# A mixture-of-experts stage with 78 blocks of two 128-row units instead of 92 blocks of 256 rows of one pair

### What does this kernel compute?

```
logits = ln(t) @ router_w + router_b            # 8 experts
top_w, sel = top_k(logits, 2); top_w = softmax(top_w)
for each of the two experts e of a token:
    gate, up = split(ln(t) @ Wgu[e] + bgu[e])    # 128 -> 2 x 256
    out = ((up + 1) * gate * sigmoid(1.702 * gate)) @ Wd[e] + bd[e]   # 256 -> 128
    t += top_w[e] * out
```

### Which lines change?

A block still has 256 rows, but they are now two units of 128 rows. Regions are counted in units, and a block takes two units that follow one another in the list of all units, whatever their pairs are; if the second is of another pair, it needs other weights. The bound is 156 units, 78 blocks. The first unit's operands come from the packed weight tile `weights` by registers as before. The second unit's weights (1664 fp16 numbers in each of 128 partitions, 416 KB, an expert's `w1`, `w2` and `b2`) are copied for every step by a DMA from `weights` to one of 8 places of a ring, `e_fed`, at addresses that TensorE knows without registers. SP issues these copies: after the two loads of rows of block n (one for each unit) come the two copies for block n-2, each once the step 8 before has left its place of the ring (`y_psum`). TensorE waits for a copy at the head of `inner`. `inner` does 24 matmuls of 128 columns instead of 12 of 256, `outer` the same 14 as before. The tables are of twice as many columns (units instead of blocks, and a second set of words). The rows of nobody are 128 behind each pair instead of 256.

On TensorE, one step of `inner` in the middle of the stage before: ISA is a register instruction or a wait, `w_hl` is the tile `w1_hl`, `e_xt` is x transposed.

The diff, cut to its core:

```diff
-BLOCK = 256
-REGION = B * TOK + BLOCK
-BLOCKS = 92
+UNIT = 128
+BLOCK = 2 * UNIT
+REGION = B * TOK + UNIT
+BLOCKS = 78
 TURN = 8
-TURNS = 2 * BLOCKS // TURN
+LOOPS = (2 * BLOCKS // TURN - 1) // 2
 SLOTS = 8
 BEHIND = 4
-WORDS = TURNS + 1
+WORDS = 2 * BLOCKS // TURN + 2
+LEAD = 2
...
+W1, W2, WB = 4 * I, 4 * C, C
...
-    put(1, "next_pair", np.tile(packed[1:] - packed[:-1], (P, 5)))
-    looked = (TURN * r[:, None] - BEHIND) // 2 + np.arange(5)[None, :]
-    put(1, "block_no", np.concatenate([looked, r[:, None]], 1) * 1.0)
-    put(1, "block_row", r[:, None] * float(BLOCK))
+    put(1, "next_pair", np.tile(packed[1:] - packed[:-1], (P, 10)))
+    looked = 2 * ((TURN * r[:, None] - BEHIND) // 2 + np.arange(5)[None, :])
+    put(1, "unit_no", np.concatenate([looked, looked + 1, 2 * r[:, None], 2 * r[:, None] + 1], 1) * 1.0)
+    put(1, "unit_row", np.stack([2 * r, 2 * r + 1], 1) * float(UNIT))
...
+def weight_parts(packed):
+
+    return (packed[:, :, 0:W1].rearrange("p e (l i) -> p e l i", l=2),
+            packed[:, :, W1:W1 + W2].rearrange("p e (l q c) -> p e l q c", l=2, q=2),
+            packed[:, :, W1 + W2:W1 + W2 + WB])
...
-                row = eng.value_load(ffn["tail_i"][0:1, g:g + 1], min_val=g * REGION, max_val=(g + 1) * REGION - BLOCK)
-                eng.dma_start(rows_dram[bass.ds(row, BLOCK)].rearrange("(n p) w -> p n w", p=P), ffn["nobody"][:]).then_inc(s.nobody_in, 16)
+                row = eng.value_load(ffn["tail_i"][0:1, g:g + 1], min_val=g * REGION, max_val=(g + 1) * REGION - UNIT)
+                eng.dma_start(rows_dram[bass.ds(row, UNIT)], ffn["nobody"][:]).then_inc(s.nobody_in, 16)
...
-            step(v.tensor_scalar(cnti[:], cnt[:], float(BLOCK - 1), None, ALU.add))
-            step(v.tensor_scalar(cnti[:], cnti[:], BLOCK.bit_length() - 1, None, ALU.arith_shift_right))
+            step(v.tensor_scalar(cnti[:], cnt[:], float(UNIT - 1), None, ALU.add))
+            step(v.tensor_scalar(cnti[:], cnti[:], UNIT.bit_length() - 1, None, ALU.arith_shift_right))
...
+        fed = sb("e_fed", [P, TURN, W1 + W2 + WB], F16)
...
             def load(n, slot, rounds):
 
-                row = sp.value_load(ffn["first_i"][0:1, n:n + 1] if isinstance(n, int) else ffn["first_i"][0:1, bass.ds(n, 1)],
-                                    min_val=0, max_val=G * REGION)
                 need(sp, r_out[slot], 32 * rounds)
-                sp.dma_start(xg[:, slot], rows_dram[bass.ds(row, BLOCK)].rearrange("(n p) w -> p n w", p=P)).then_inc(x_in[slot], 16)
-            for n in range(SLOTS):
-                load(n, n, 0)
+                for half in range(2):
+                    row = sp.value_load(ffn["first_i"][0:1, half, at(n)], min_val=0, max_val=G * REGION)
+                    sp.dma_start(xg[:, slot, half], rows_dram[bass.ds(row, UNIT)]).then_inc(x_in[slot], 16)
+
+            def second_words(turn):
+
+                return sp.value_load(ffn["word_i"][0:1, 1, at(turn)], min_val=0, max_val=64 ** 5 - 1)
+
+            def second_weights(k, ring, word, digit):
+
+                e = (word // 8 ** (digit + 1 - 2 * (digit % 2))) % 8
+                need(sp, s.y_psum, k - TURN + 1)
+                sp.dma_start(fed[:, ring:ring + 1], ffn["weights"][:, bass.ds(e, 1)]).then_inc(fed_in[ring], 16)
+
+            def eight(m, first, last, loads):
+
+                word = None
+                for i in range(first, last):
+                    if i < loads:
+                        load(SLOTS * m + i, i, m)
+                    if i < LEAD and isinstance(m, int) and m == 0:
+                        continue
+                    turn = 0 if i < 5 else 1
+                    if word is None or i == 5:
+                        word = second_words(2 * m + turn)
+                    for u in range(2):
+                        far = 2 * (i - LEAD) + u
+                        second_weights(2 * SLOTS * m + far, far % TURN, word, far - TURN * turn + BEHIND)
+            eight(0, 0, SLOTS, SLOTS)
             with sp.Fori(1, BLOCKS // SLOTS) as m:
-                for i in range(SLOTS):
-                    load(SLOTS * m + i, i, m)
-            for n in range(BLOCKS // SLOTS * SLOTS, BLOCKS):
-                load(n, n % SLOTS, n // SLOTS)
+                eight(m, 0, SLOTS, SLOTS)
+            for m in range(BLOCKS // SLOTS, -(-(BLOCKS + LEAD) // SLOTS)):
+                eight(m, 0, min(SLOTS, BLOCKS + LEAD - SLOTS * m), BLOCKS - SLOTS * m)
...
-                x2 = [xt[:, slot % 2, l, :] for l in range(2)]
+                pe.wait_ge(fed_in[j], 16 * (2 * rounds + slot // 4) + 16)
                 for bank, part, free, psum in ((2, 0, s.act_done, s.g_psum), (4, 2, s.hid_done, s.u_psum)):
                     need(pe, free, k - 1)
                     for q in range(2):
                         at = (part + q) * P
-                        o = ps[:, bank + i, q * BLOCK:(q + 1) * BLOCK]
-                        hi, lo = (w1_hl[:, bass.ds(e, 1), l, at:at + P].rearrange("p o c -> p (o c)") for l in range(2))
-                        t.matmul(o, hi, x2[0], start=True, stop=False)
-                        t.matmul(o, hi, x2[1], start=False, stop=False)
-                        last = t.matmul(o, lo, x2[0], start=False, stop=True)
+                        for half in range(2):
+                            x2 = [xt[:, slot % 2, l, half * P:(half + 1) * P] for l in range(2)]
+                            o = ps[:, bank + i, q * BLOCK + half * P:q * BLOCK + (half + 1) * P]
+                            if half:
+                                hi, lo = (w1_fed[:, j, l, at:at + P] for l in range(2))
+                            else:
+                                hi, lo = (w1_hl[:, bass.ds(e, 1), l, at:at + P].rearrange("p o c -> p (o c)") for l in range(2))
+                            t.matmul(o, hi, x2[0], start=True, stop=False)
+                            t.matmul(o, hi, x2[1], start=False, stop=False)
+                            last = t.matmul(o, lo, x2[0], start=False, stop=True)
...
-                    t.matmul(o, ones16[:], b2_hl[:, bass.ds(e, 1), :].rearrange("p o c -> p (o c)"), start=True, stop=False)
+                    bias = b2_fed[:, j, :] if half else b2_hl[:, bass.ds(e, 1), :].rearrange("p o c -> p (o c)")
+                    t.matmul(o, ones16[:], bias, start=True, stop=False)
                     for q in range(2):
                         hi, lo = (hid_hl[:, i, l, q, half * P:(half + 1) * P] for l in range(2))
-                        whi, wlo = (w2_hl[:, bass.ds(e, 1), l, q, :].rearrange("p o c -> p (o c)") for l in range(2))
+                        if half:
+                            whi, wlo = (w2_fed[:, j, l, q, :] for l in range(2))
+                        else:
+                            whi, wlo = (w2_hl[:, bass.ds(e, 1), l, q, :].rearrange("p o c -> p (o c)") for l in range(2))
...
-            "w1_hl": sb("w1_hl", [P, E, 2, 2 * I], F16),
-            "w2_hl": sb("w2_hl", [P, E, 2, 2, C], F16), "b2_hl": sb("b2_hl", [P, E, C], F16),
-            "tail_i": sb("tail_i", [P, G], I32), "first_i": sb("first_i", [1, BLOCKS], I32), "word_i": sb("word_i", [1, WORDS], I32),
-            "nobody": sb("nobody", [P, 2, ROW]),
+            "weights": sb("weights", [P, E, W1 + W2 + WB], F16),
+            "tail_i": sb("tail_i", [P, G], I32), "first_i": sb("first_i", [1, 2, BLOCKS], I32),
+            "word_i": sb("word_i", [1, 2, WORDS], I32),
+            "nobody": sb("nobody", [P, ROW]),
```

More of the change, by code:

```diff
@@ L50 @@
 QG = 1.702
[L51 removed]
+assert 2 * BLOCKS >= (B * TOK - G) // UNIT + G
+W1, W2, WB = 4 * I, 4 * C, C
 HALF = 64
@@ L1237, in _ @@
+            step(v.tensor_copy(word[:], row.rearrange("o (t h) p -> o h t p", h=2)[:, 0, :, 0:WORDS]), False)
+            step(v.tensor_copy(word_i[:], row.rearrange("o (t h) p -> o h t p", h=2)[:, 1, :, 0:WORDS]))
             step(v.tensor_scalar(word_i[:], word_i[:], 18, None, ALU.logical_shift_left))
@@ L1253, in in_turns @@
     turn(0, 0, 0, lambda k: k >= 0)
-    with eng.Fori(0, TURNS // 2) as two:
+    with eng.Fori(0, LOOPS) as two:
         turn(2 * two + 1, two, 1, lambda k: True)
         turn(2 * two + 2, two + 1, 0, lambda k: True)
-    turn(TURNS, TURNS // 2, 1, lambda k: k < 2 * BLOCKS, max(lag for lag, _ in stages))
+    end = 2 * BLOCKS + max(lag for lag, _ in stages)
+    for m in range(2 * LOOPS + 1, -(-end // TURN)):
+        turn(m, m // 2, m % 2, lambda k: k < 2 * BLOCKS, min(TURN, end - TURN * m))
 def experts(nc, ident, ffn, rows_dram, out):
-    w1_hl, w2_hl, b2_hl = ffn["w1_hl"], ffn["w2_hl"], ffn["b2_hl"]
     out_rows = out.rearrange("b a t c -> (b a t) c")
@@ L1282, in experts @@
             r4_out r5_out r6_out r7_out""".split()})
+        fed_in = [ctx.enter_context(nc.semaphore("e_fed%d_in" % i)) for i in range(TURN)]
+        w1_hl, w2_hl, b2_hl = weight_parts(ffn["weights"][:])
+        w1_fed, w2_fed, b2_fed = weight_parts(fed[:])
         x_in = [s["x%d_in" % i] for i in range(SLOTS)]
```

70 lines of the change are left out of this document (35 added, 35 removed).

### What does the profiler show before the change?

The page is one execution under the profiler, slowest core; times in us unless marked ns, Lnnn a source line. Parts: engine busy times, 40 slices in busy tenths (PEclk is TensorE's granted clock), DMA queues, the critical chain, the costliest instruction groups (busy, mean ns, idle before and its releaser), DMA issues. The chain is left out here.

```text
span 1185.9 us, 39530 instructions
## 1 busy us (share of the span) xinstructions
PE 1023.3 (86%) x12967; PEld 853.7 (72%) x12967; DVE 887.0 (75%) x2181; ACT 711.9 (60%) x1446; POOL 582.3 (49%) x630
## 2 busy tenths in 40 slices
PE   4799999999986888788788762399999999999995
PEld 3477777787773446667666651399999999999995
DVE  4677777777764338787787784299999999999995
ACT  1276665666542346766667641377777777777773
POOL 0426656565666414556555565044444444544544
PEclk9899999999997778999999995699999999999998
DMA  8010000000103001121121125622222221222110
GB/s 315 20 46 30 30 29 30 29 29 29 39 3 108 1 18 55 44 66 52 61 68 50 61 74 104 100 58 54 55 61 59 59 54 50 64 60 53 45 25 1
DMA packets 72368, 64.90 MB, mean 55 GB/s; under 512 B 9812, under 2 KB 58227, under 8 KB 72237
## 3 DMA queue, kind: packets, MB, share of 16 engines
q1 hardware_dynamic: 57132, 43.46, 13.1%
q0 software_dynamic: 10016, 17.16, 4.7%
q10 hardware_dynamic: 5090, 2.32, 1.3%
HBM read 33.44 MB, written 24.72 MB: 49 GB/s over the span
## 5 line engine op out<-in xcount | busy, mean ns | idle before, releaser
L1318 POOL DMA_INDIRECT out<-e_y,e_xg x184 | 183.8, 999 | 78.2 <-issue 78.0
L1366 PE MATMUL e_ps<-e_xt,w_hl 128*128 128x256 f16 x736 | 201.4, 274 | 1.4 <-DVE e_xt L1457 1.3
L1367 PE MATMUL e_ps<-e_xt,w_hl 128*128 128x256 f16 x736 | 201.3, 274 | 0.0
L1368 PE MATMUL e_ps<-e_xt,w_hl 128*128 128x256 f16 x736 | 201.2, 273 | 0.0
L810 POOL DMA_INDIRECT rows<-m_rows,m_place x128 | 127.1, 993 | 44.2 <-issue 44.2
L251 POOL TENSOR_SCALAR vm<-v,early 128x512 f32<-128x512 f32 x96 | 148.7, 1566 | 0.0
L1383 PE MATMUL e_ps<-w_hl,e_hid_hl 128*128 x736 | 144.1, 220 | 0.0
L1382 PE MATMUL e_ps<-w_hl,e_hid_hl 128*128 x736 | 143.7, 219 | 0.0
L1384 PE MATMUL e_ps<-w_hl,e_hid_hl 128*128 x736 | 143.7, 219 | 0.0
L1449 DVE SCALAR_TENSOR_TENSOR e_hid_hl<-e_hid,e_hid_hl 128x512 f16<-128x512 f32 x184 | 127.5, 693 | 20.1 <-ACT e_hid_hl L1422 19.9
L1443 DVE SCALAR_TENSOR_TENSOR e_hid<-e_ps,e_act 128x512 f32<-128x512 f32 x184 | 126.0, 685 | 3.3 <-PE e_ps L1368 3.2
(11 more groups left out here) (248 smaller groups left out, 2595.8 us busy)
## 6 DMA issues: line engine op xcount, KB each, us to landing
e_xg<-rows SPq DMA_DIRECT2D x92, 133.0 KB
resid<-in_x SPq DMA_DIRECT2D x8, 1024.0 KB, 14.7
xb<-in_x SPq DMA_DIRECT2D x32, 256.0 KB, 2.6
m_rows<-resid SPq DMA_DIRECT2D x32, 256.0 KB, 2.7
out<-e_y,e_xg POOLq DMA_INDIRECT x184, 2.3
m_w_f<-in_L_ffn_gate_up_proj SPq DMA_DIRECT2D x1, 2048.0 KB, 8.6
rows<-m_rows,m_place POOLq DMA_INDIRECT x128
rows<-nobody SPq DMA_DIRECT2D x15, 133.0 KB, 7.8
```

Of the source, the lines that this page charges most:

```text
L1318: nc.gpsimd.indirect_dma_start(out_rows, bass.IndirectOffsetOnAxis(ap=who, axis=0), y[:, slot, i, :], None, bounds_check=B * TOK - 1, oob_ ...
L1366: t.matmul(o, hi, x2[0], start=True, stop=False)
L1367: t.matmul(o, hi, x2[1], start=False, stop=False)
L1368: last = t.matmul(o, lo, x2[0], start=False, stop=True)
```

### How long did it take before?

| | |
|---|---|
| median of 3 runs | 1189.16 us (1189.03 to 1190.62) |
| profiled execution | 1187.7 us, span 1185.9 us |
| PE, DVE, ACT, POOL busy over the span | 1023.3, 887.0, 711.9, 582.3 us |
| granted TensorE clock, mean | 0.943 |
| the expert stage, 755 us to the end | 36% of the span |

### What did the forecast say?

TensorE was taken to bound the expert stage at 4.44 us a block, VectorE 0.37 us behind. The span summed to 1185.9 - 62.2 + 12.5 - 8.5 + 5 = 1132.7 us, forecast time 1136 us, range 1123 to 1168.

### Did it help?

The kernel now needs 2.8% less time.

The changed kernel takes 1156.46 us (median of 4 runs, 1155.15 to 1157.79) where the kernel before takes 1189.89 us on the same chip. The ratio is 0.972, with an interval of 0.971 to 0.973. The forecast was 1136 us, 20 us too fast; the sign and the range (1123 to 1168) hold.

What follows compares the result with a forecast made beforehand.

Steps and rivals of the forecast that it cites:

- (1): Expert stage: 14 blocks fewer at 4.44 us each, -62.2 us, whatever the routing.
- (2): Matmuls of the other 78 blocks: `inner` in twice as many matmuls, +0.05 us a block; lower bound of the period 4.49.
- (3): TensorE's queue: more weight loads and matmuls, a fourth semaphore in `inner`, +0.11 us a block; bounds nothing to 0.54.
- (4): Weight copies issued by SP: in time with 5 us to spare, costing nothing in the steady state; DMA at 80%.
- (5): Seam ahead of the stage: nobody's rows halved, last landing sooner after last issue, -8.5 us, bounds -6 and -9.5.
- (6): Start of the stage: first copy issued behind six row loads delays the first `inner`, +5 us, bounds +4 and +7.
- A: TensorE's queue never gets a lead and becomes the bound: period 4.95 to 5.25, some 1175 us; chance 0.10.
- B: Weight loads in `inner` come into the open on TensorE: period 5.5, 1206 us, slower; chance 0.05.
- C: DMA is the bound, copies running at 168 GB/s: 6.0 us a block, 1245 us, slower; chance 0.06.
- D: TensorE's queue keeps its lead and the seam gains its full share: 1120 to 1125 us; chance 0.05.
- The signs named beforehand: Profile signs: period 4.60, DMA share near 0.8; waits of `inner` for e_fed beyond the first, or share near 1, mean C.

Runs made afterwards that it cites:

- e3_split_inner: Kernel before the change, with only `inner` split into 24 matmuls of 128 columns instead of 12 of 256: 1194.5 us, ratio 1.0044 to before.
- e1_no_copies: Changed kernel with only the first eight weight copies made, later steps reusing those weights: 1137.2 us, ratio 0.9564 to the kernel before.
- e9_wait_once: e1_no_copies, with TensorE waiting for `e_fed` only in the first eight steps: 1126.7 us, ratio 0.9470 to the kernel before.
- e2_small_copies: Changed kernel with all its DMAs, but copies after the first eight move 416 instead of 3328 bytes a partition: 1139.7 us, ratio 0.9583 to before.
- e6_packed_rows: Changed kernel with both units' first rows packed into one number, so SP loads one register a block instead of two: 1139.1 us, ratio 0.9583 to before.
- e4_nobody_256: Changed kernel with 256 rows of nobody behind each pair again instead of 128: 1168.5 us, ratio 0.9834 to the kernel before.
- e13_fewer_alone: Changed kernel with only fewer TensorE waits for semaphores that imply one another: 1160.3 us, ratio 0.9716 to the kernel before.
- e14_third_load: Changed kernel with one more, unused register load in SP's queue for every block: 1221.8 us, ratio 1.0252 to the kernel before.
- e12_before_fewer: Kernel before the change, with only fewer TensorE waits for semaphores that imply one another: 1191.6 us, ratio 0.9973 to before.

### Why was the prediction right, and where its 20 us are?

(1) **14 blocks fewer, -62.2 us**: as counted.

(2) **The matmuls, +0.05 a block**: right, by the pitch of 0.056 us, and by the +0.08 of e3_split_inner.

(3) **TensorE's queue, +0.11 a block**: too small, yet not the whole miss. The added matmuls brought 0.03 over their pitch (e3_split_inner). The fourth semaphore, which the working put at 0.12 a step at most, 0.24 a block, brought 0.20 a block (4.72 against 4.52), nearly all of it and not the fifth that I took. This term is thus 0.23 instead of 0.11, which makes 78 x 0.12 = 9.4 us. The step that says that the lead hides most of it nearly holds for three blocks in four (4.5 to 4.6 us in e1_no_copies against 4.47 in e9_wait_once) and fails in the fourth (5.3 against 4.7). Within the bounds of 4.49 to 5.03 it came out at 4.72.

(4) **The copies, nothing**: this is the step that failed. It said that SP has "some 3.9 us of 4.6" to do and that its wait of 3.3 us a block fills. SP's work is 4.35 us a block when the copies are small (e2_small_copies), 0.45 more than I worked out: from the end of one issue to the end of the next a load of rows takes 1.22 us there and a copy 0.82 (medians), where 1.14 and 0.75 were put, and the loads of words and single long issues make the rest. With full copies it is 4.94, since two register loads take 0.27 us more each while they are in flight. Two loads of rows at "1.14 us each" were read at the start of the stage, where nothing was in flight. The working even had the sentence for this case, "the period becomes SP's", but no price. By the ratios it costs 16 to 18 us (e6_packed_rows, e1_no_copies). In the profiled executions the stage alone is 12.1 to 14.4 us shorter without this cost (374.0 to 371.7 against 386.1, in e6_packed_rows, e1_no_copies and e2_small_copies); with the 9.4 us of (3) that is 21.5 to 23.8, the whole miss of the stage, 23.3.

Its other half is right, and better than forecast. The DMA share is 0.64 where 0.8 was forecast. Without the copies it is 0.20, so in 200 us with 81 copies issued each one took 0.44 x 200 / 81 = 1.1 us of the DMA engines instead of 1.4. The Trainium skill (DMA: Bandwidth & Descriptors, Bandwidth) gave an estimated 2.9 us for such a copy, for DMAs from HBM issued by GpSimd; here the measurement decides, 1.1.

(5) **Nobody's rows, -8.5 us**: 755.57 to 747.10 is -8.5, and SP's wait is 4.3 us, a little over the 2 to 4 forecast. Put back, they cost 10 us in the seam (e4_nobody_256, 11.7 less the 1.4), a little more than the bound of 9.5.

(6) **The first copy, +5 us**: 9.8 against 5.2 us from the first load to the first `inner`, +4.6.

The sum of what was measured, in profiled executions: the stage was forecast at 412.5 - 62.2 + 12.5 = 362.8 us and took 386.1, +23.3. The first `inner` came 0.4 earlier than forecast (756.90 against 757.27), and from the last matmul to the end it is 10.3 instead of 12.6 us, -2.3. Together +20.6, the distance of the spans 1153.3 and 1132.7.

Of the period's +0.50 us over before, then, 0.08 are the split, 0.20 the wait on TensorE, and 0.22 SP. They are not independent parts, though: with SP as it is, TensorE's share can't be got back alone (e13_fewer_alone), and with SP relieved the next bound stands at 4.72.

The rivals. **A** had nearly the right size of period (its range begins at 4.95), but another cause: the period is SP's, and TensorE's queue alone gives 4.72. **B**, weight loads in the open, is refuted by the pitch of 0.056 us from `weights`; the Trainium skill (TensorE: Matmul & The Clock Gate, Back-to-back issue gap), with about 81 ns per matmul in such a stream, is not what the trace shows here either. (The 1279 us worked out from it leave out the -3.5 us of the seam that the other rivals' sums have; with them it is 1276.) **C**, DMA as the bound, is refuted by e6_packed_rows: the same copies, the same share, 16 us less. **D** did not come, and the kernels with both queues relieved only come near its 1120 to 1125 us (1125.5 to 1127 by their ratios). What was left out is the rival that SP's queue is the bound. That the range holds the time is therefore partly luck: its upper end was worked out for TensorE's queue and the seam, and nothing in it priced SP; one register load a block more would have made the change slower than no change (e14_third_load, 1.0252). The signs named beforehand would have misled as well: "waits of `inner` for a DMA of e_fed" were to stand for rival C. They were there, 12 of them, and came from SP.

### What carries over to other kernels?

Before hanging more DMAs on a queue, add up its instructions for a whole period, with the registers, waits and asserts between the issues, and take the durations from a stretch that has the traffic the change will bring. An engine that only issues may be the bound when its own waits are gone from the profile; an instruction more or less on it tells (e14_third_load, e6_packed_rows). The engine that waits then names the DMA, not the queue. And two bounds can lie so near to each other that relieving one alone shows nothing (e13_fewer_alone) or half (e6_packed_rows) of what both together give: relieve both at once before one is called harmless.

### What did the runs show of the hardware?

A register load from SBUF on SP takes 0.27 us, and 0.55 (median, up to 0.95) where copies of 416 KB within SBUF are in flight; copies of 52 KB at the same rate of issue do not slow it (0.28). It depends on how far the load stands behind the issue of the copies: of three loads one behind the other (e14_third_load) the first two took 0.62 and 0.75 us, and the third, some 2.8 us behind the last issue, 0.27. Loads of `word_i`, which stand behind the two loads of rows and so about 3 us behind the last issue of a copy, stay at 0.28 us in the changed kernel too:

```profile
L1319 SPq TENSOR_LOAD <-word_i x20: 263/276/281, 753.0 to 1120.8; - x20
```

Issuing a copy takes 0.50 us, and of a load of rows 0.34; single ones take up to 1.4 and 1.0 us. Which resource the register load shares with the copies wasn't tried. The Trainium skill (DMA: Bandwidth & Descriptors, Latency and other measured facts) gives a `tensor_load` a floor of about 600 ns; here it is under half of that when no copy is in flight.

A wait that is satisfied long before costs TensorE next to nothing while its queue has a lead (e12_before_fewer: six fewer a block gave 3 us in all). Two more a block cost 0.20 us a block in e1_no_copies against e9_wait_once, most of it in the blocks where a register load has emptied the queue.
